# Keys and queries projected for all heads at once and spread to their rows through DRAM

**Profiler page.** How to read it: one execution, slowest core, us unless ns; L and a number is a source line. 1 busy time by engine, 2 the same in 40 slices (tenths; PEclk the granted TensorE clock), 3 DMA queues, 4 the chain that set the end, 5 groups by cost and what they waited for, 6 DMA issues and landing times.

```text
span 195.3 us, 3769 instructions
## 1 busy us (share of the span) xinstructions
PE 177.5 (91%) x1282; PEld 128.8 (66%) x1282; DVE 125.0 (64%) x302; ACT 120.8 (62%) x245; POOL 83.4 (43%) x133
## 2 busy tenths in 40 slices
PE   6443899989999988999999999989999999999993
PEld 5333679655584634537455556535999999999993
DVE  2279979985798799999889789334227333221212
ACT  4950357877748762658868688796942896147340
POOL 2067926964697829977968233130001000000000
PEclk9875589999999999999999999999999999999999
DMA  5930018640000001131130000000000000000000
GB/s 106 278 108 0 2 40 262 211 124 27 3 0 0 3 0 40 61 104 55 40 125 28 0 0 3 0 0 3 0 0 5 2 0 3 19 9 3 0 0 27
DMA packets 7506, 8.27 MB, mean 42 GB/s; under 512 B 1208, under 2 KB 4800, under 8 KB 7488
## 3 DMA queue, kind: packets, MB, share of 16 engines
q1 hardware_dynamic: 6784, 7.68, 13.0%
q10 hardware_dynamic: 704, 0.36, 0.9%
HBM read 6.60 MB, written 0.26 MB: 35 GB/s over the span
## 4 chain that ended last, share of the span: by engine, by line
PE 67%; DVE 22%; issue 6%; DMA 1%; ACT 1%; POOL 1%; DVEq 0%; POOLq 0%
PE s L708 38%; PE avp L708 17%; DVE negmax L529 10%; PE misc L708 8%; DVE q_op L578 2%; DMA x_sb<-x_dram 1%; DVE stats L503 1%; PE misc L748 1%; DVE q_rows L551 1%; DVE negmax_parts L538 1%; DVE own_part L561 1%; DVE negmax_parts L537 1%; PE misc L755 1%; PE misc L724 1%; POOL rstd L274 1%
## 5 line engine op out<-in xcount | busy, mean ns | idle before, releaser
L529 DVE TENSOR_REDUCE negmax<-s 128x1 f32<-128x512 f32 (+1 forms) x96 | 60.2, 682 | 6.8 <-PE s L708 6.5
L427 ACT ACTIVATE probs<-s 128x512 f32<-128x512 f32 x96 | 53.6, 594 | 14.6 <-PE s L708 13.7
L312 POOL TENSOR_SCALAR q_op<-negmaxT,col 8x256 fp32r<-8x256 f32 x64 | 31.7, 507 | 17.8 <-ACT negmaxT L415 17.8
L437 ACT ACTIVATE probs<-s,col 128x256 f32<-128x256 f32 x64 | 24.8, 483 | 15.9 <-PE s L708 12.5
L708 PE MATMUL s<-k_cross,q_op 128*128 128x512 f32 x64 | 26.6, 439 | 1.6 <-DVE negmax L529 1.1
L708 PE MATMUL s<-q_op,k_cross 128*128 128x512 f32 x64 | 26.6, 441 | 0.6 <-ACT probs L427 0.5
L367 ACT ACTIVATE flat<-misc,col 128x256 f32<-128x256 f32 (+1 forms) x26 | 13.0, 538 | 15.2 <-PE misc L708 13.7
L274 POOL TENSOR_TENSOR rstd<-veps,mhalf 128x2 f32<-128x2 f32 (+1 forms) x8 | 6.7, 835 | 30.7 <-DVE veps L508 30.6
L708 PE MATMUL s<-k_self,q_op 128*128 128x256 f32 x64 | 14.4, 339 | 5.8 <-DVE k_self L563 5.7
L708 PE MATMUL s<-wT_hi,w_hi 128*128 128x256 f32 x64 | 19.0, 297 | 0.0
L708 PEld LDWEIGHTS s<-k_cross,q_op 128*128 128x128 f32 x64 | 12.0, 188 | 9.7 <-issue 4.1
(11 more groups left out here) (99 smaller groups left out, 291.7 us busy)
## 6 DMA issues: line engine op xcount, KB each, us to landing
w_sb<-w_dram SPq DMA_DIRECT2D x16, 256.0 KB, 3.2
q_op<-q_rows SPq DMA_DIRECT2D x24, 48.0 KB
pw<-proj_dram SPq DMA_DIRECT2D x4, 256.0 KB, 7.4
c_sb<-ctx_in_dram SPq DMA_DIRECT2D x2, 256.0 KB, 8.6
aw<-attn_w_dram SPq DMA_DIRECT2D x1, 256.0 KB, 8.5
out_dram<-x SPq DMA_DIRECT2D x2, 128.0 KB, 1.8
x_sb<-x_dram SPq DMA_DIRECT2D x1, 128.0 KB, 2.8
x_sb<-x_dram ACTq DMA_DIRECT2D x1, 128.0 KB, 7.4
```

Of the source, the lines that this page charges most:

```text
L312: nc.gpsimd.tensor_scalar(q_op[0:MAX_ROWS, b, groups[gi], j, :], negmaxT[:, u % 2, L * gi:L * (gi + 1)].bitcast(F32), col[0:MAX_ROWS, MAX_ ...
L427: nc.scalar.activation(probs[:, n % NP_TILES, :], s2[:, n % S2_BANKS, :], ACT.Exp, scale=SCALE).then_inc(probs_ready, 1)
L437: last = nc.scalar.activation(probs[:, 2 * (n % 3) + cp, L * q:L * (q + 1)], fc1_ring[f % 4][:, L * q:L * (q + 1)], ACT.Gelu, bias=c(FC1_B ...
L529: nc.vector.tensor_reduce(dst, scores, AXX, ALU.max, negate=True).then_inc(s1_read, 1)
```

**Starting point.**

- time, median of 3 runs: 196.27 us (195.21 to 197.34)
- profiled execution: 197.05 us, span 195.3 us
- PE, DVE, ACT, POOL busy: 91%, 64%, 62%, 43%
- chain that ended last: PE 67%, DVE 22%, issue 6%, DMA 1%
- granted TensorE clock, mean: 0.965 of full

**Reference program.**

```python
q = _ln(latents, sa_ln_g, sa_ln_b)
x = latents + _mha(q, q, sa_in_w, sa_in_b, sa_out_w, sa_out_b)
qc = _ln(x, ca_q_ln_g, ca_q_ln_b)
kv = _ln(tokens, ca_kv_ln_g, ca_kv_ln_b)
x = x + _mha(qc, kv, ca_in_w, ca_in_b, ca_out_w, ca_out_b)
return _fuse_moe(x, moe_ln_g, ...)      # router, top 2 of 8, gelu experts
# in _mha, with dh = 8:
scores = jnp.einsum('bhqd,bhkd->bhqk', q, k) / jnp.sqrt(jnp.float32(dh))
attn = jax.nn.softmax(scores, axis=-1)
```

**Modification.** The cross keys of both batches (`kc`), the self queries and keys of batch 1 (`sc`) and the cross queries of batch 1 (`cc`) are projected with plain weights for all 16 heads at once: one matmul in place of four. The result is rounded (`first_parts`, mask 1.0) and its rest taken (`split`, into `low`) once. SyncE stores parts and rests to DRAM at the rows that the operands need (`store`), and loads the laid-out operand back (`spread`). The eight maxima rows of the keys are written to DRAM early (`edge`). Batch 0's self operands and cross queries keep the old way. All engines' written-out orders are new; one buffer of probabilities is given up (12 to 11).

```diff
-NP_TILES = 12
+NP_TILES = 11
+SPREAD = (("cc", 1), ("kc", 0), ("kc", 1), ("sc", 1))
 DIRECT = (("cq", 0, 0), ("sk", 0, 0), ("sq", 0, 0),)
...
+            for n in k_rows:
+                sp.dma_start(k_rows[n].rearrange("(j r) g c -> j r (g c)", r=STRIP)[:, 0:MAX_ROWS, :],
+                             edge[:, :, 0:G * (S if n[0] == "kc" else L)]).then_inc(ld_edge, 16)
...
+            def store(kind, b, k):
...
+                place = (q_place if to_q else k_rows)[item].rearrange("(j r) g c -> j (r g) c", r=STRIP)
+                place = place[:, G * (MAX_ROWS + DH * i):G * (MAX_ROWS + DH * (i + 1)), :]
+                if rest:
+                    sp.wait_ge(split_ready, j + 1)
+                    sp.dma_start(place, low[:, at].bitcast(F32)).then_inc(lo_out[item], 16)
+                else:
+                    sp.wait_ge(part_ready, j + 1)
+                    sp.dma_start(place, part[:, j % STAGES, at].bitcast(F32)).then_inc(hi_out[item], 16)
+
+            def spread(kind, b, k):
...
+                sp.wait_ge(hi_out[item], 64 if kind == "sc" else 32)
+                sp.wait_ge(lo_out[item], 32 if kind == "sc" else 16)
+                if kind == "kc" or kind == "sc" and k == 0:
+                    op = k_cross if kind == "kc" else k_self
+                    sp.wait_ge(ld_edge, 16 * len(k_rows))
+                    sp.dma_start(op[:, b].rearrange("p g c -> p (g c)").bitcast(F32), k_rows[item].rearrange("r g c -> r (g c)")
+                                 ).then_inc(k_in[item], 16)
+                    return
+                j = k - 1 if kind == "sc" else k
+                if kind == "sc":
+                    sp.wait_ge(wiped[b], G)
+                else:
+                    sp.wait_ge(s2_full, 16 * (b + 1))
+                at = slice(STRIP * j + MAX_ROWS, STRIP * (j + 1))
+                sp.dma_start(q_op[at, b, :, j, :].bitcast(F32), q_place[item][at]).then_inc(q_in[item][j], 16)
...
-                elif kind == "ck":
-                    _, b, g = item
-                    pe.wait_ge(ld_pw[CK], 16)
-                    wait_read(pe, ("cT", b))
-                    last = mm(m, pw[:, CK, g, :], cT[:, :])
+                elif kind == "kc":
+                    pe.wait_ge(ld_cw, 16)
+                    wait_read(pe, ("cT", item[1]))
+                    last = mm(m, cw[:, CK, :], cT[:, :])
+                elif kind in ("sc", "cc"):
+                    b = item[1]
+                    pe.wait_ge(ld_cw, 16)
+                    wait_read(pe, ("yT" if kind == "cc" else "xT", b))
+                    for at, bias in split_parts(item)[1]:
+                        last = mm(m[:, at], cw[:, bias - PLAIN_B, :], xT[:, b, :])
...
+                    nc.vector.tensor_tensor(low[:, w], flat[:, j % STAGES, w], part[:, j % STAGES, w].bitcast(F32),
+                                            ALU.subtract).then_inc(split_ready, 1)
```

More of the change, by code:

```diff
@@ L31 @@
 BIAS = MAX_ROW + 4
-FC1_B = BIAS + 4 * G
+PLAIN_B = BIAS + 3 * G
+FC1_B = PLAIN_B + 4
 NCOLS = FC1_B + E * NC1
-SK, SQ, CK, CQ = range(4)
+SK, SQ, CQ, CK = range(4)
 SV, SO, CV, CO = range(4)
@@ L61, in places, with xattn_moe @@
     return {(kind, *map(int, at)): n for n, (kind, *at) in enumerate(words)}
+SPREAD = (("cc", 1), ("kc", 0), ("kc", 1), ("sc", 1))
 DIRECT = (("cq", 0, 0), ("sk", 0, 0), ("sq", 0, 0),)
 MISC, SPLITS, NORMS = places(BANKS), places(SPLITS), places(NORMS)
-def xattn_moe(nc, x, ctx_in, proj, attn_w, cols, rows, rb, w1, w2, rw, b2, ident, tri, out):
+LOWS = {n: k for k, n in enumerate(n for n in SPLITS if n in SPREAD)}
+def xattn_moe(nc, x, ctx_in, proj, plain, attn_w, cols, rows, rb, w1, w2, rw, b2, ident, tri, edge, out):
     with ExitStack() as stack:
@@ L114, in xattn_moe @@
         part = sb("part", [128, STAGES, 512], F32R)
+        low = sb("low", [128, 512], F32R)
         own_part = sb("own_part", [128, L], F32R)
@@ L137, in xattn_moe @@
         acc = x1
+        k_rows = {("kc", b): nc.dram_tensor(f"k_rows{b}", [128, G, S], F32, kind="Internal").ap() for b in range(B)}
+        k_rows[("sc", 1)] = nc.dram_tensor("k_rows_self", [128, G, L], F32, kind="Internal").ap()
+        q_place = {n: nc.dram_tensor(f"q_place_{n[0]}", [128, G, L], F32, kind="Internal").ap() for n in SPREAD if n[0] != "kc"}
         s1 = ps("s1", [128, S1_BANKS, 512])
@@ L147, in xattn_moe @@
         ld_c = [sem(f"ld_c{b}") for b in range(B)]
-        ld_pw = [sem(f"ld_pw{k}") for k in range(4)]
+        ld_pw = [sem(f"ld_pw{k}") for k in range(3)]
+        ld_cw, ld_edge = sem("ld_cw"), sem("ld_edge")
         ld_aw, ld_col, ld_row, ld_rb = sem("ld_aw"), sem("ld_col"), sem("ld_row"), sem("ld_rb")
@@ L168, in xattn_moe @@
         max_rows = sem("max_rows")
+        hi_out = {n: sem(f"hi_out_{n[0]}{n[1]}") for n in SPREAD}
+        lo_out = {n: sem(f"lo_out_{n[0]}{n[1]}") for n in SPREAD}
+        k_in = {n: sem(f"k_in_{n[0]}{n[1]}") for n in k_rows}
+        q_in = {n: [sem(f"q_in_{n[0]}{j}") for j in range(4)] for n in q_place}
         strips = {n: sem(f"strips_{n[0]}{n[1]}{n[2]}") for n in DIRECT}
@@ L209, in split_parts, with width @@
         def split_parts(item):
-            kind, b, i = item
-            if kind == "ck":
-                return CK, LO_K, [(slice(0, S), i)], k_cross[:, b, i, :]
+            kind, b, *i = item
+            if kind == "kc":
+                return None, [(slice(0, S), PLAIN_B + CK)], None
+            if kind == "sc":
+                return None, [(slice(0, L), PLAIN_B + SQ), (slice(L, 2 * L), PLAIN_B + SK)], None
+            if kind == "cc":
+                return None, [(slice(0, L), PLAIN_B + CQ)], None
             which, mask, op = {"sk": (SK, LO_K, k_self[:, b]), "sq": (SQ, LO_Q, q_rows), "cq": (CQ, LO_Q, q_rows)}[kind]
-            return (which, mask, [(slice(L * k, L * (k + 1)), 2 * i + k) for k in range(2)],
-                    op[:, 2 * i:2 * i + 2, :].rearrange("p g c -> p (g c)"))
+            return (mask, [(slice(L * k, L * (k + 1)), BIAS + G * which + 2 * i[0] + k) for k in range(2)],
+                    op[:, 2 * i[0]:2 * i[0] + 2, :].rearrange("p g c -> p (g c)"))
+        def width(item):
+            return L if item[0] == "cc" else 512
         block = stack.enter_context(nc.Block())
@@ L246, in set_q @@
                              ).then_inc(q_set[(a, b, i)][j], 16)
+            def store(kind, b, k):
+                item = (kind, b)
+                j = SPLITS[item]
+                to_q = kind == "cc" or kind == "sc" and k in (0, 2, 4)
+                if kind == "sc":
+                    i, at = ((0, slice(0, L)), (0, slice(L, 2 * L)), (2, slice(0, L)), (1, slice(L, 2 * L)),
+                             (1, slice(0, L)), (2, slice(L, 2 * L)))[k]
+                else:
+                    i, at = ((0, 2, 1) if to_q else (0, 1, 2))[k], slice(0, width(item))
+                rest = i == (1 if to_q else 2)
+                place = (q_place if to_q else k_rows)[item].rearrange("(j r) g c -> j (r g) c", r=STRIP)
[7 more added lines that the diff above has]
+            def spread(kind, b, k):
+                item = (kind, b)
+                sp.wait_ge(hi_out[item], 64 if kind == "sc" else 32)
[7 more added lines that the diff above has]
+                j = k - 1 if kind == "sc" else k
+                if kind == "sc":
+                    sp.wait_ge(wiped[b], G)
+                else:
+                    sp.wait_ge(s2_full, 16 * (b + 1))
+                at = slice(STRIP * j + MAX_ROWS, STRIP * (j + 1))
+                sp.dma_start(q_op[at, b, :, j, :].bitcast(F32), q_place[item][at]).then_inc(q_in[item][j], 16)
             def load_w1(e):
@@ L254, in load_w2 @@
                 sp.dma_start(w2_sb[:, e], w2[:, e]).then_inc(ld_w2, 16)
[L256 to L261, removed]
+            set_q(0, 0, 1, 0); set_q(0, 0, 1, 1); set_q(0, 0, 1, 2); set_q(0, 0, 1, 3); store("sc", 1, 0); store("sc", 1, 1)
+            store("sc", 1, 2); store("sc", 1, 3); store("sc", 1, 4); store("sc", 1, 5); spread("sc", 1, 0)
+            spread("sc", 1, 1); spread("sc", 1, 2); spread("sc", 1, 3); spread("sc", 1, 4); store("kc", 0, 0)
+            store("kc", 0, 1); store("kc", 0, 2); spread("kc", 0, 0); load_w2(0); load_w1(0); load_w1(1); load_w2(1)
+            load_w2(2); load_w2(3); load_w2(4); load_w2(5); load_w2(6); load_w2(7); set_q(1, 0, 1, 0); load_w1(2)
+            set_q(1, 0, 1, 1); set_q(1, 0, 1, 2); load_w1(3); set_q(1, 0, 1, 3); store("kc", 1, 0); store("kc", 1, 1)
+            load_w1(4); store("kc", 1, 2); load_w1(5); store("cc", 1, 0); store("cc", 1, 1); spread("kc", 1, 0)
+            store("cc", 1, 2); spread("cc", 1, 0); spread("cc", 1, 1); spread("cc", 1, 2); load_w1(6); spread("cc", 1, 3)
+            load_w1(7)
             out_t = out.rearrange("(t p) d -> p t d", p=128)
@@ L289, in first_parts @@
                     pool.wait_ge(ld_col, 16)
-                mask = split_parts(item)[1]
```

(118 more changed lines are left out.)

148 lines of the change are left out of this document (67 added, 81 removed).

**Predicted.** The prediction took TensorE as nearly full from about 30 us with VectorE beside it, so removed work must leave both. 196.3 less 9 for removed work plus 1 for trips gave 188.3, stated as 188.0 us, range 184.0 to 194.0.

**Effect.** New time over old: 1.056, so slower.

The changed kernel takes 207.74 us (median of 4 runs, 206.79 to 208.24) against 196.81 us of the kernel before on the same chip: a ratio of 1.056, 95% interval 1.0475 to 1.0645. The span of the profiled execution grew from 195.3 to 205.0 us.

A forecast was written before the change was run, and what follows sets the result against it.

The forecast's parts named there:

- The removed work: Cross-key and other projections on TensorE, splits on VectorE: about 10 us and about 8 us were to go.
- ten products: GpSimd and ScalarE were to lose ten products and ten evictions each, mostly off the chain of waits.
- What it is worth on the path: Whole kernel: 9 us off the end, between TensorE's and VectorE's gains, as the chain passes between them.
- The start: Where VectorE builds the first operands: stays about as long, as one context statistic leaves and a split enters.
- the price of the trips: Four trips through DRAM: store plus read 5 to 8 us, mostly hidden behind some ten maxima; about 1 us lost.
- The sentence for the other side: SyncE issues in order, trips arrive late: four expose some 4 us each, 203 us; slower by over 1% 0.08.

**Why the prediction was wrong.**

The forecast was 188.0 us with a range of 184 to 194; the kernel took 207.7 us, against 196.8 us before.

The main cause is that each store to DRAM runs on 4 of the 16 DMA engines, because its destination has 4 blocks as its outermost dimension. While such stores ran nearly alone, the DMA engines were 0.26 to 0.27 busy in the mean and moved 86 to 100 GB/s. The last store of a trip took 5.9 to 7.8 us from issue to landing, behind the others in the queue, and what was queued behind it waited too. With the same bytes written to 128 adjoining rows, and every wait and order kept, the kernel took 195.5 us: 12.2 us back, a little more than the whole loss of 10.9 us. (The rows then stand in another order than the operands need, so this measures the price and is no kernel to use.) A store's semaphore was updated five times in the trace of the change, once behind the issue and four times at landing, and sixteen times with 128 rows. With each store cut in four, to the same rows of DRAM as in the change, every piece made sixteen updates and the self keys' rest landed 2.9 us after its first issue in place of 5.87 us, so it is the shape of the transfer and not the place; the kernel still took 207.5 us, since SyncE needed 12.5 us to issue 24 pieces. The Trainium skill, page "DMA: Bandwidth & Descriptors", section "Why a DMA increments its semaphore by 16 and not by 1", says that a DMA uses the largest number of engines up to 16 that divides the slowest dimension of both sides; by that rule this store has 4, and the trace agrees with its 0.26 to 0.27 and its four updates at landing.

The new orders of issue and the buffer of probabilities that was given up are in all these runs, so they are not what made the kernel slower: with them, and the trips out of the way, it took 190.9 us.

- **The removed work was sized right.** About 10 us were to go from TensorE and about 8 us from VectorE. The projections fell from 24.0 to 14.2 us, the splits from 13.5 to 5.6 us (3.1 + 1.4 + 0.7 + 0.4). GpSimd lost ten products as forecast; ScalarE lost fifteen evictions (26 to 11) where ten were forecast, and neither was a term of the sum.
- **What it is worth on the path was put too high.** 9 us were to come off the end. With the stores wide, no read waiting for its store (older rows are read in place of its own) and a buffer of its own for the cross queries' rest, the kernel took 190.9 us against 196.9: 6.0 us, with trips, stores and issues still done beside the path. By the traces, that kernel was 2.0 us behind the one before at the first scores (19.8 against 17.8 us), 7.9 us ahead at the first cross scores (60.0 against 67.9) and 5.6 us ahead at the experts (130.7 against 136.3). So 9.9 us came off between the first scores and the cross scores; the start lost 2.0 us and the cross stage 2.3 us. The start was forecast to stay about as long, but VectorE now lays both groups of batch 0's queries into the operand (2.02 us each) and makes a split before the first scores, where it laid one group. Why the cross stage gave back 2.3 us was not isolated.
- **The step that failed is the price of the trips:** "a store plus a read should be 5 to 8 us", with most of it hidden behind about 7 us of other work and about 1 us lost. The work to hide behind was there: after the last store of the self operands was issued, TensorE went on for 6.6 us (27.8 to 34.4 us). But the keys landed 9.2 us after that issue, at 37.0 us, and TensorE stood still until 38.4 us. For the cross keys of the second batch store and read took 13.8 us (86.0 to 99.8), for its cross queries 11.0 us until TensorE went on (93.4 to 104.4). The price came from one load of 256 KB in 3.2 us, whose outermost dimension is 128 partitions. A store with an outermost dimension of 4 is another transfer, and a trip has several: the six stores of the self operands hold 768 KB, at the measured 86 GB/s some 9 us (an estimate), and they took from 23.0 to 33.7 us.
- **The narrow stores are 12.2 us, the waits behind them 4.6 us.** From 207.7 to 190.9 us, 16.8 us were lost to the trips where 1 us was forecast. 12.2 us came back with wide stores. The other 4.6 us came back when, on top of these, the reads stopped waiting and the cross queries' rest got a buffer of its own. Taken the other way round the parts are nearly the same: 4.4 us for the waits and the buffer first (203.4 us), then 12.5 us for the wide stores. With wide stores alone the queries' rest, issued at 85.4 us behind the 1 MB read of the keys issued at 83.2, still took 5.4 us, and TensorE waited 3.4 us for the queries.
- **The sentence for the other side came close in size** (four trips, 16 us exposed, 203 us), with SyncE's order and late trips as the mechanism. Order alone was not it: with every order and wait kept and only the stores wide, the kernel took 195.5 us. The waits alone were not it either: with reads that waited for no store, and the narrow stores left, it still took 203.4 us. The freed reads took 8.6 to 10.5 us to land, where they had taken 3.3 to 6.9 us. The Trainium skill, page "DMA: Bandwidth & Descriptors", section "Queues, rings and completion order", says that each DMA engine consumes the descriptors of a queue in order, and these landings agree: of the sixteen updates of the freed 512 KB read, issued at 26.0 us, twelve came by 31.3 us and four only from 34.8 to 36.1 us, as if it waited on the 4 engines that the stores fill.
- **A wait that looked costly was not.** VectorE stood still for 4.0 us until a shared buffer was stored; with a buffer of its own, and nothing else changed, the kernel took 208.0 us, and TensorE waited 8.0 us for the queries in place of 3.3.

**What to carry to other kernels.**

Price a DMA by its access patterns on both sides, not only by its bytes: look at the outermost dimension, and in the profile at the DMA engines' mean busy share while that transfer alone runs. Count all the bytes that a trip puts in the queue, and not its last transfer alone. A narrow transfer also delayed what stood behind it in its queue, so freeing a reader from its wait gave little while the queue was full. Cutting it into several issues moved the cost to the issuing engine, here 0.42 us each; stores with a wide outermost dimension did not pay that. A kernel with wide stores whose rows also stand where the operands need them was not run.

**What the runs showed of the hardware that was not expected.**

- The clock followed the hole. After TensorE had been idle from about 90.4 to 94.1 us, the granted clock of the changed kernel from 94 to 97 us was 0.50, the 1.2 GHz level of the two, and with it `s<-k_cross,q_op` matmuls took 0.63 to 0.77 us where their median is 0.40. After the first hole (34.4 to 38.4 us) it was 0.55 from 40 to 42 us. So a hole cost more than its own length. With wide stores TensorE was idle from 91.7 to 94.2 us, and the clock was 1.00 from 95 to 97 us.
- A store on 4 DMA engines held back a quarter of a wide transfer: the expert load issued at 86.6 us behind such stores had twelve of its sixteen semaphore updates by 90.0 us and the last four at 92.3 to 93.5 us. In the kernel before, a load of the same size issued at 81.86 us had all sixteen from 83.9 to 84.7 us.
- Stores to DRAM that use the engines well are quick to land: a piece of 32 KB 1.56 us after its issue, and 1.87 us from the issue of one wide store of 128 KB to the issue of the read that waits for it.
